# Reciprocals of the softmax sums and the layer norm's scale as powers on GpSimd in place of logarithm and exponential on ScalarE

## What was changed

The logarithm and exponential of the softmax sums leave ScalarE: GpSimd raises the sums to the power -1, in two instructions of 64 partitions x 512 columns per block, from the tile of copies into the tile of reciprocals. The layer norm's scale becomes variance plus 1e-5, added on VectorE, to the power -0.5 on GpSimd (128 x 4). The exponents stand in a small tile that GpSimd fills at the start; the transferred constant 1e-5 goes. GpSimd's queue, which also issues the weights' transfers, gets a new order: in attention it goes by batches of two steps, and issues the next pair's weights in the last batch of a pair. The transfer of the position table moves from the 21st to the 23rd hidden chunk.

```diff
...
                 def hidden_done(hc):
                     gpsimd.wait_ge(up_done, 1 + max(GU_AT[hc, q] for q in range(4)))
 
+                def scale_of(g):
+                    gpsimd.wait_ge(var_done, g + 1)
+                    if g == 0:
+                        gpsimd.wait_ge(powers_set, 2)
+                    gpsimd.tensor_tensor(rstd[g % 2][:], lnv[g % 2][:], powers[:, 0:4], ALU.pow
+                                         ).then_inc(rstd_done, 1)
+
+                def reciprocals(blk):
+                    gpsimd.wait_ge(av_read, 2 * (blk + 1))
+                    if blk == 0:
+                        gpsimd.wait_ge(ones_set, 4)
+                    else:
+                        gpsimd.wait_ge(rs_done, blk)
+                        gpsimd.wait_ge(ao_done, blk)
+                    gpsimd.tensor_tensor(rs[0:64, :], avs[0][64:128, :],
+                                         powers[64:128, 4:5].broadcast_to([64, 512]), ALU.pow)
+                    gpsimd.tensor_tensor(rs[64:128, :], avs[1][0:64, :],
+                                         powers[0:64, 4:5].broadcast_to([64, 512]), ALU.pow
+                                         ).then_inc(rs_done, 1)
+
+                gpsimd.memset(powers[:, 0:4], -0.5).then_inc(powers_set, 1)
+                gpsimd.memset(powers[:, 4:8], -1.0).then_inc(powers_set, 1)
                 for hc in range(HC):
+                    if hc == 4:
+                        for g in range(4):
+                            scale_of(g)
+                    if hc in (9, 13, 17, 21):
+                        scale_of((hc - 9) // 4 + 4)
                     if hc >= 4:
                         hidden_done(hc - 4)
                     gpsimd.dma_start(out=wgu[hc % 4][:], in_=d["wgu"][hc]).then_inc(wgu_landed[hc % 4], 16)
-                    if hc == 20:
+                    if hc == 22:
                         gpsimd.wait_ge(xn_done, NT)
                         gpsimd.dma_start(out=pos[:], in_=d["pos"]).then_inc(pos_landed, 16)
                         gpsimd.wait_ge(turn_done, NT)
...
                         for par in range(2):
                             gpsimd.wait_ge(g_spilled[par], 16 * 2 * EC)
                     gpsimd.memset(vv[i][:, :, 64:128], 1.0).then_inc(ones_set, 1)
-                for p in range(1, NP):
-                    gpsimd.wait_ge(fill_full, kq_ready(p - 1))
-                    gpsimd.dma_start(out=wqk[:], in_=d["wqk"][p]).then_inc(wqk_landed, 16)
-                    if p in (1, 3):
-                        duo = (p + 3) // 2
-                        gpsimd.wait_ge(fill_full, 1 + UNIT["v", duo - 2, NT - 1])
-                        gpsimd.dma_start(out=wv[duo % 2][:], in_=d["wv"][duo]).then_inc(wv_landed[duo % 2], 16)
-                gpsimd.wait_ge(fill_full, kq_ready(NP - 1))
-                gpsimd.dma_start(out=wo, in_=wo_rows).then_inc(wo_landed, 16)
+                gpsimd.wait_ge(fill_full, kq_ready(0))
+                gpsimd.dma_start(out=wqk[:], in_=d["wqk"][1]).then_inc(wqk_landed, 16)
+                gpsimd.wait_ge(fill_full, 1 + UNIT["v", 0, NT - 1])
+                gpsimd.dma_start(out=wv[0][:], in_=d["wv"][2]).then_inc(wv_landed[0], 16)
+                for b in range(NBATCH):
+                    for k in (2 * b - 2, 2 * b - 1):
+                        if k >= 0 and is_last(k):
+                            reciprocals(block_of(k))
+                    p = b // PB
+                    if b % PB == PB - 1 and p < NP - 2:
+                        gpsimd.wait_ge(fill_full, kq_ready(p + 1))
+                        gpsimd.dma_start(out=wqk[:], in_=d["wqk"][p + 2]).then_inc(wqk_landed, 16)
+                        if p == 1:
+                            gpsimd.wait_ge(fill_full, 1 + UNIT["v", 1, NT - 1])
+                            gpsimd.dma_start(out=wv[1][:], in_=d["wv"][3]).then_inc(wv_landed[1], 16)
+                    if b % PB == PB - 1 and p == NP - 2:
+                        gpsimd.wait_ge(fill_full, kq_ready(NP - 1))
+                        gpsimd.dma_start(out=wo, in_=wo_rows).then_inc(wo_landed, 16)
+                reciprocals(NP * NJ - 1)
 
             @block.tensor
             def _(tensor):
...
                 def turn(n):
                     if n == 0:
-                        tensor.wait_ge(consts_landed, 48)
+                        tensor.wait_ge(consts_landed, 32)
...
 
             @block.scalar
             def _(scalar):
-                def scale_of(g):
-                    scalar.wait_ge(stats_done, 4 * (g + 1))
-                    if g == 0:
-                        scalar.wait_ge(consts_landed, 48)
-                    scalar.activation(lnv[g % 2][:], mv[g % 2][:].rearrange("p (i two) -> p i two", two=2)[:, :, 1],
-                                      AF.Ln, bias=eps[:, 0:1]).then_inc(rstd_ln, 1)
-                    scalar.wait_ge(rstd_ln, g + 1)
-                    scalar.activation(rstd[g % 2][:], lnv[g % 2][:], AF.Exp, scale=-0.5).then_inc(rstd_done, 1)
-
                 def turned_out(n):
                     scalar.wait_ge(turn_done, n + 1)
                     scalar.copy(xn_tile(n), turned[n % 2].rearrange("p (ec t) -> p ec t", ec=EC)
                                 ).then_inc(turn_read, 1)
 
-                scale_of(0)
                 for n in range(4):
                     turned_out(n)
                 for u in range(len(GU)):
-                    if u in LN_OWN:
-                        scale_of(LN_OWN[u])
                     if u in (2, 6, 12):
                         g = {2: 1, 6: 2, 12: 3}[u]
                         for n in range(4 * g, 4 * g + 4):
...
                         scalar.wait_ge(silu_done, u - 1)
                     scalar.activation(tg[u % 2][:], gate[u % 3], AF.Tanh, scale=1.0 / 254.0
                                       ).then_inc(tanh_done, 1)
-                    for g in rstd_after(u):
-                        scale_of(g)
                     for n in turn_after(u):
                         turned_out(n)
 
...
                     else:
                         scalar.wait_ge(g_done, v - 1)
                     scalar.activation(tg[v % 2][:], down_of(v), AF.Tanh, scale=CG).then_inc(tanh2_done, 1)
-
-                def log_sum(blk, hd):
-                    if hd == 0:
-                        scalar.wait_ge(av_read, 2 * (blk + 1))
-                        if blk >= 1:
-                            scalar.wait_ge(ao_done, blk)
-                        scalar.activation(rs[0:64, :], avs[0][64:128, :], AF.Ln).then_inc(ln_done, 1)
-                    else:
-                        scalar.activation(rs[64:128, :], avs[1][0:64, :], AF.Ln).then_inc(ln_done, 1)
-
-                def reciprocal(blk):
-                    scalar.wait_ge(ln_done, 2 * (blk + 1))
-                    scalar.activation(rs[:], rs[:], AF.Exp, scale=-1.0).then_inc(rs_done, 1)
 
                 for k in range(NSTEP):
                     p, j, i, _ = STEP[k]
...
                         scalar.wait_ge(av_done, k - 3)
                     scalar.activation(ex[k % 4][:], sc[k % 2][:], AF.Exp, scale=SM,
                                       bias=bias[:, NJ * p + j:NJ * p + j + 1]).then_inc(exp_done, 1)
-                    for ago in (5, 6, 7):
-                        for last in (k - ago, k - ago + 1):
-                            if last >= 0 and last - last % 2 == k - ago and is_last(last):
-                                if ago == 5:
-                                    log_sum(block_of(last), 0)
-                                elif ago == 6:
-                                    log_sum(block_of(last), 1)
-                                else:
-                                    reciprocal(block_of(last))
-                log_sum(NP * NJ - 1, 0)
-                log_sum(NP * NJ - 1, 1)
-                reciprocal(NP * NJ - 1)
 
             @block.vector
             def _(vector):
...
                     if n % 4 == 0 and n >= 8:
                         vector.wait_ge(xn_done, n - 4)
                     vector.bn_aggr(mv[n // 4 % 2][:, 2 * (n % 4):2 * (n % 4) + 2], s[:]).then_inc(stats_done, 1)
+                    if n % 4 == 3:
+                        vector.wait_ge(stats_done, n + 1)
+                        vector.tensor_scalar(lnv[n // 4 % 2][:], mv[n // 4 % 2][:].rearrange(
+                            "p (i two) -> p i two", two=2)[:, :, 1], 1e-5, None, ALU.add).then_inc(var_done, 1)
 
                 def normalise(n):
                     g, i = n // 4, n % 4
```

More of the change, by code:

```diff
@@ L56, in host_inputs @@
         ident=np.eye(128, dtype=bf), ones=np.ones((128, 128), dtype=bf),
-        eps=np.full((128, 1), 1e-5, np.float32),
         wqk=np.ascontiguousarray(np.stack([columns(Wk, 128), columns(Wq, 128)], axis=2)
@@ L194, in stats_after @@
     return [4 * g + u - a for g, a in LN_AT.items() if 0 <= u - a < 4]
-def rstd_after(u):
-    return [g for g, a in LN_AT.items() if u - a == 4]
 def norm_after(u):
@@ L214, in build_program @@
```

(13 more changed lines are left out.)

## The program it belongs to

```python
xn = _layernorm(x, axis=-1)            # (x - m) / sqrt(var + 1e-5)
q = split_heads(xn @ Wq) + pos; k = split_heads(xn @ Wk) + pos; v = split_heads(xn @ Wv)
scores = einsum('bhqd,bhkd->bhqk', q, k) * 1024 ** -0.5      # causal mask
attn = softmax(scores, axis=-1)        # exp(...) / sum of exp(...)
s = merge_heads(einsum('bhqk,bhkd->bhqd', attn, v)) @ Wo
gate = xn @ wg.T; up = xn @ wu.T       # weights int32 / 127
g = silu((silu(gate) * up) @ wd.T)
out = x + s * g
```

## Baseline

| | |
|---|---|
| time, median of 3 runs | 1461.4 us (1459.32 to 1461.61) |
| profiled execution: its own time, span of its slowest core | 1461.53 us, 1459.6 us |
| spans of the 8 cores | 1453.9 to 1459.6 us |
| TensorE matmul busy | 1324.9 us, 91% of the span |
| ScalarE busy | 762.9 us, 52% |
| VectorE busy | 640.5 us, 44% |
| GpSimd busy | 32.1 us, 2% |
| ScalarE and TensorE busy from 660 to 1250 us (590 us of attention) | 478.7 us and 549.4 us |

### One profiled run, no edit

The page is one execution under the profiler, slowest core; times in us unless marked ns, Lnnn a source line. Parts: engine busy times, 40 slices in busy tenths (PEclk is TensorE's granted clock), DMA queues, the critical chain, the costliest instruction groups (busy, mean ns, idle before and its releaser), DMA issues.

```text
span 1459.6 us, 22582 instructions; the slowest of 8 cores (1453.9 to 1459.6 us)
## 1 busy us (share of the span) xinstructions
PE 1324.9 (91%) x7264; PEld 603.5 (41%) x7264; DVE 640.5 (44%) x1376; ACT 762.9 (52%) x831; POOL 32.1 (2%) x54
## 2 busy tenths in 40 slices
PE   1779999999999999799999999999999999887997
PEld 1334444444444444354444444444444444332332
DVE  3544554554321112554454454454544544443535
ACT  1332322322111110028788888877888888888771
POOL 0000000000000001000000000000000000000000
PEclk9889999999999999999999999999999999999998
DMA  9304433415133442010000000100000001017984
GB/s 233 116 1 66 94 48 83 101 30 87 29 65 88 94 94 65 1 30 1 2 14 1 15 16 1 15 1 1 15 1 16 1 1 16 1 13 172 221 221 125
DMA packets 31245, 80.22 MB, mean 55 GB/s; under 512 B 3744, under 2 KB 3872, under 8 KB 31008
## 3 DMA queue, kind: packets, MB, share of 16 engines
q0 software_dynamic: 7520, 28.31, 12.7%
q1 hardware_dynamic: 23616, 50.47, 12.4%
HBM read 90.31 MB, written 16.78 MB: 73 GB/s over the span
## 4 chain that ended last, share of the span: by engine, by line
PE 80%; ACT 7%; issue 6%; DVE 4%; DMA 2%; SPq 0%; ACTq 0%; DVEq 0%
PE sc L439 16%; PE av L537 13%; PE pf L481 10%; PE sc L516 9%; PE sc L463 8%; PE av L439 8%; PE pf L489 8%; ACT ex L627 4%; PE av L463 4%; PE pf L503 3%; DMA eps_s<-eps 1%; ACT rs L614 1%; DVE avs L777 1%; PE pf L496 1%; ACT xn L576 1%
## 5 line engine op out<-in xcount | busy, mean ns | idle before, releaser
L627 ACT ACTIVATE ex<-sc,bias 128x1024 bf16<-128x1024 f32 x544 | 578.1, 1111 | 214.6 <-PE sc L516 213.3
L537 PE MATMUL av<-ex,vv 128*128 128x512 bf16 (+3 forms) x1280 | 284.1, 348 | 21.9 <-DVE avs L777 13.2
L439 PE MATMUL sc<-xn,wgu 128*128 128x512 bf16 x1024 | 232.1, 385 | 4.0 <-ACT xn L576 4.0
L516 PE MATMUL sc<-qq,kk 64*128 64x512 bf16 (+3 forms) x1280 | 184.1, 351 | 37.4 <-ACT ex L627 36.0
L481 PE MATMUL pf<-xn,wqk_s 128*128 128x512 bf16 x768 | 195.3, 380 | 2.0 <-issue 0.4
L537 PEld LDWEIGHTS av<-ex,vv 128*128 128x128 bf16 x1280 | 117.4, 98 | 147.8 <-issue 47.6
L439 PEld LDWEIGHTS sc<-xn,wgu 128*128 128x128 bf16 x1024 | 100.6, 99 | 125.9 <-issue 11.2
L489 PE MATMUL pf<-wv,xn 128*128 128x256 bf16 x1024 | 131.9, 273 | 10.1 <-DVE kk L711 5.8
L516 PEld LDWEIGHTS sc<-qq,kk 64*128 64x128 bf16 x1280 | 54.0, 93 | 173.6 <-issue 164.5
L439 PE MATMUL av<-xn,wgu 128*128 128x512 bf16 x512 | 118.5, 385 | 1.2 <-ACT xn L576 1.2
L463 PE MATMUL sc<-h,wd 128*128 128x512 bf16 x528 | 115.8, 379 | 0.0
(11 more groups left out here) (59 smaller groups left out, 777.2 us busy)
## 6 DMA issues: line engine op xcount, KB each, us to landing
wgu<-wgu POOLq DMA_DIRECT2D x24, 512.0 KB, 6.4
xo<-x_own SPq DMA_DIRECT2D x16, 512.0 KB, 18.4
xr<-x_oth SPq DMA_DIRECT2D x16, 512.0 KB, 5.5
g_spill<-ag SPq DMA_DIRECT2D x32, 256.0 KB, 3.6
gs<-g_spill SPq DMA_DIRECT2D x32, 256.0 KB, 8.4
xs<-x_t SPq DMA_DIRECT2D x32, 256.0 KB, 8.7
out_t<-os SPq DMA_DIRECT2D x32, 256.0 KB, 6.0
wd<-wd POOLq DMA_DIRECT2D x8, 768.0 KB, 7.8
```

Of the source, the lines that this page charges most:

```text
L439: mm = tensor.matmul(dst, wgu[hc % 4][:, first + ec * 128:first + (ec + 1) * 128], xn_group(q)[:, ec, :], start=(ec == 0), stop=(ec == EC ...
L516: mm = tensor.matmul(sc[k % 2][:, hd * 512 + c0:hd * 512 + c0 + w], kk[p % 2][hd * 64:(hd + 1) * 64, slot * 128:(slot + 1) * 128], qq[p % ...
L537: mm = tensor.matmul(av[hd][:, q0:q0 + w], vv[p % 4][:, slot, hd * 64:hd * 64 + 128], ex[k % 4][:, hd * 512 + c0:hd * 512 + c0 + w], start ...
L627: scalar.activation(ex[k % 4][:], sc[k % 2][:], AF.Exp, scale=SM, bias=bias[:, NJ * p + j:NJ * p + j + 1]).then_inc(exp_done, 1)
```

## Timing with the edit

New time over old: 4.468, so slower.

The changed kernel takes 6579.6 us (median of 4 runs, 6495.5 to 6604.3) against 1460.45 us before: a ratio of 4.468, 95% interval 4.432 to 4.504.

The account below looks back on a forecast made before the run. The prediction took TensorE to bound the attention stage, waiting mostly for ScalarE. Its terms, -24 (ScalarE) - 5 (layer norm) + 2 (last block's powers), gave about -27 us, so 1434 us; range 1418 to 1600 us.

Parts of the forecast that it names:

- The price of a power, "about 2 us": Attention, GpSimd: each 512-column power takes about 2 us, between 0.45 and 3.8 us; only the last block adds 2 us.
- The rival: a power too slow for its place: Attention: at 6 us per power every block holds VectorE about 4.3 us, giving 1530 us; chance of slower 0.46.
- Room of 7.7 us per block: Attention block's end: 7.7 us between VectorE's copies of the sums and its scaling, so each power may last 3.8 us.
- 20 to 28 us regained from ScalarE: Attention: removing 60.0 us from ScalarE's queue returns 20 to 28 of TensorE's 36.0 us wait for exponentials.
- 3 to 8 us from the layer norm: Layer norm, four early groups: dropping 1283 ns table loads and the wait for the constant gains 3 to 8 us.

## Afterwards

### Why the prediction was wrong

The main cause is the price of a power on GpSimd: 81.92 us for 512 columns, twice in a row for each of 32 blocks, with VectorE waiting in order behind it and TensorE behind VectorE. With nothing but the operation changed to a multiplication, 1.04 and 1.16 us per instruction, the kernel took 1402.7 us, against 6525.8 with the power.

- **The price of a power, "about 2 us".** This step failed, by a factor of 41: a power took 81.92 us, and GpSimd, which the prediction had off the path, made VectorE stand 5110.8 us. The prediction had a lower bound, 0.45 us from a memset's pace, and took for an upper bound what it thought the place would allow, 3.8 us. What a place allows says nothing of what an operation costs. No row of the profile before priced the operation, and the estimate then leaned to the side on which the change pays. The Trainium skill's page "GPSIMD Engine Reference", section 3.1, gives 4497 ns for an addition of two inputs of 2048 columns, by which 512 columns are an estimated 1.12 us; the multiplication agrees with 1.04 us, the power takes 79 times as long as that.
- **The rival: a power too slow for its place.** Its mechanism was right: VectorE, held at the scaling, holds masks and fills, and TensorE stands. It put the time at 1530 us for 6 us per power and some 60 us more for each further microsecond, which gives 1530 + 75.9 x 60 = 6084 us at 81.92 us; measured were 6525.8. Two powers in each of 32 blocks are 64 us per microsecond, which is most of what is missing. The price that the rival assumed was too small, and so the stated range ended at 1600 us.
- **Room of 7.7 us per block.** The prediction counted the 7.7 us from the end of VectorE's copies to its scaling as room for the two powers. This failed on a reading of the row: the scaling's own row said that VectorE had been idle for 4.76 of them, waiting for the old reciprocal. That wait was the old cost and no room. What VectorE has to do in between takes about 2.9 us, both by that row and with the multiplication in place of the power. Two powers of 16 columns, 2.90 us each, should have vanished in 7.7 us; the changed kernel with powers of 16 columns alone took 1430.0 us, 27.3 more than with the multiplication.
- **20 to 28 us regained from ScalarE.** Right for the wait that it named, but incomplete. With the layer norm's part of the change alone the kernel took 1439.0 us; with the multiplication, which takes the reciprocals off ScalarE too, it took 1402.7, 36 us less. TensorE's wait for the exponentials gave 36.5 - 10.8 = 25.7 us of that, within the range. Its wait for VectorE's copies gave 12.0 - 4.9 = 7.1 us more, which the prediction did not count: the copies had stood behind scalings that waited for ScalarE, and that wait of VectorE fell from 78.7 to 6.1 us.
- **3 to 8 us from the layer norm.** Undersized, and for another reason than the table loads and the constant that it named: the layer norm's part alone took 21 us off, to 1439.0 us. ScalarE had to take the logarithm of the next group's variance before it could copy the tiles of the group that TensorE was waiting for. The kernel before with only these two steps exchanged, all table loads and the constant kept, took 1440.6 us. GpSimd's small power, 1.03 us, was a way out of that order.

### What to carry to other kernels

An operation that no row of a profile prices is measured by itself before it goes into a loop: here one instruction of 512 columns decided a factor of 4.5, while on 4 columns it cost 1.03 us and was harmless. Room for a slower step is counted from where its consumer would arrive with no wait, so the idle time in the consumer's row is taken off first. When moving an instruction to another engine helps, look whether it only stood ahead of more urgent work: in the layer norm exchanging two steps in the old engine's queue gave 1.3%, the move to GpSimd 1.4%.

### What the runs showed of the hardware

GpSimd's power costs some 0.4 us and about 159 ns per column: 1.03 us for 4 columns on 128 partitions, 2.90 and 81.92 us for 16 and 512 columns on 64. A multiplication of the same form took 1.04 us for 512 columns in the first of its two places in a block and 1.16 us in the second.

A busy GpSimd is not always a harmful neighbour to VectorE. VectorE's bf16 square of 512 columns takes 0.425 us on average in the kernel before. Beside the multiplication it took 0.88 us in one block; beside a power of 16 columns it took 0.42. Beside a power of 512 columns it depends on when the square comes, as two squares beside the power that starts at 1427.82 us in the changed kernel show:

```profile
1428.38 0.76 DVE L711 TENSOR_TENSOR sq<-kk 128x512 bf16<-128x512 bf16 x1
...
1436.90 0.42 DVE L711 TENSOR_TENSOR sq<-kk 128x512 bf16<-128x512 bf16 x1
```

The first came 0.56 us into the power and ended at 1.32 us; so did the square beside the multiplication, 1.32 us after that one's start. The second came 9.1 us into the power and was not slowed. In the changed kernel's trace every square that came 0.43 to 0.86 us into a power ended at 1.31 or 1.32 us, so VectorE is held up in an estimated first 1.32 - 0.42 = 0.9 us of a power of 512 columns. The squares that came later, up to 9.4 us into a power, were not slowed; none came later than that.

The Trainium skill's page "Advanced Engine Details and Errata", section "VectorE Performance Modes", says that VectorE's second port to SBUF is shared with GpSimd and that GpSimd's instructions and VectorE's two-port ones block each other. Its table gives `tensor_tensor`, which the square is, no two-port mode, so by that section it would not be slowed; the 0.88 and 0.76 us show that it is. By what means, no run here shows.
